# Working through the empty slot tiles first in a mixture-of-experts stage

## The edit

The empty tiles come first: the order constant, by which tile numbers are matched, starts with tiles 14, 13 and 12, and position 3 is the first tile that holds rows. Its gather is issued ahead of the others. Turning the rows, which was done for every tile, now also branches on the expert number, with `pass_by` for an empty tile. VectorE waits for a tile's gather before it adds the residual, ScalarE waits for its own previous copy, and six small matmuls fill three PSUM regions once before the tiles begin.

```diff
+FRONT = 3
...
             pool.wait_ge(source_ready, 1)
+            gather(FRONT)
             for i in range(XS_RING):
-                gather(i)
+                if i != FRONT:
+                    gather(i)
...
             def copy_rows(i):
                 act.wait_ge(xt_ready, i + 1)
+                if i > 0:
+                    act.wait_ge(xt_copied, i)
...
-            def turn_rows(i):
-                pe.wait_ge(xs_in[i % XS_RING], 16 * (i // XS_RING + 1))
-                if i > 0:
-                    pe.wait_ge(xt_copied, i)
-                for k in range(KT):
-                    mm = nc.tensor.transpose(...)
-                mm.then_inc(xt_ready, 1)
+            for b in (XTB, YB, YB + 1):
+                for c in range(D // P):
+                    nc.tensor.matmul(bank[:, b, P * c:P * (c + 1)], ones[:, :], before[:, :], start=True, stop=True,
+                                     skip_group_check=True)
...
+            def turn_rows(i, e):
+                with pe.If(e < E):
+                    pe.wait_ge(xs_in[i % XS_RING], 16 * (i // XS_RING + 1))
+                    if i > 0:
+                        pe.wait_ge(xt_copied, i)
+                    for k in range(KT):
+                        mm = nc.tensor.transpose(...)
+                    mm.then_inc(xt_ready, 1)
+                with pe.If(e > E - 1):
+                    pass_by().then_inc(xt_ready, 1)
 
             def hidden(i, c, e):
-                if c == 0:
-                    pe.wait_ge(xt_copied, i + 1)
                 with pe.If(e < E):
+                    if c == 0:
+                        pe.wait_ge(xt_copied, i + 1)
...
-            turn_rows(0)
+            def expert_of(i):
+                return pe.value_load(expert_int[0:1, i:i + 1], min_val=0, max_val=E)
+
             pe.wait_ge(expert_ready, 1)
             pe.wait_ge(sb["fc_in"], 16 * E)
-            def expert_of(i):
-                return pe.value_load(expert_int[0:1, i:i + 1], min_val=0, max_val=E)
-
+            turn_rows(0, expert_of(0))
...
                 if i < LAST:
-                    turn_rows(i + 1)
+                    turn_rows(i + 1, expert_of(i + 1))
...
             def add_rows(i):
                 dve.wait_ge(y_ready, i + 1)
+                dve.wait_ge(xs_in[i % XS_RING], 16 * (i // XS_RING + 1))
...
-    order = np.arange(SLOT_TILES, dtype=np.float32)
+    order = np.array(list(range(SLOT_TILES - 1, SLOT_TILES - 1 - FRONT, -1)) + list(range(SLOT_TILES - FRONT)),
+                     np.float32)
```

More of the change, by code:

```diff
@@ L1234, in _, with pass_by @@
             mm.then_inc(slots_ready, 1)
-            def turn_rows(i):
-                pe.wait_ge(xs_in[i % XS_RING], 16 * (i // XS_RING + 1))
-                if i > 0:
-                    pe.wait_ge(xt_copied, i)
-                for k in range(KT):
-                    mm = nc.tensor.transpose(bank[:, XTB, P * k:P * (k + 1)], xs[:, i % XS_RING, P * k:P * (k + 1)],
-                                             ident[:, :])
-                mm.then_inc(xt_ready, 1)
+            for b in (XTB, YB, YB + 1):
+                for c in range(D // P):
+                    nc.tensor.matmul(bank[:, b, P * c:P * (c + 1)], ones[:, :], before[:, :], start=True, stop=True,
+                                     skip_group_check=True)
+            def pass_by():
+                return nc.tensor.matmul(bank[:, LGB, 0:E], ones[:, :], ones[:, 0:E], start=True, stop=True,
+                                        skip_group_check=True)
+            def turn_rows(i, e):
[4 more added lines that the diff above has]
+                    for k in range(KT):
+                        mm = nc.tensor.transpose(bank[:, XTB, P * k:P * (k + 1)], xs[:, i % XS_RING, P * k:P * (k + 1)],
+                                                 ident[:, :])
+                    mm.then_inc(xt_ready, 1)
+                with pe.If(e > E - 1):
+                    pass_by().then_inc(xt_ready, 1)
             def hidden(i, c, e):
-                if c == 0:
-                    pe.wait_ge(xt_copied, i + 1)
                 with pe.If(e < E):
+                    if c == 0:
+                        pe.wait_ge(xt_copied, i + 1)
                     if i > 0:
@@ L1257, in hidden @@
                     pass_by().then_inc(h_ready, 1)
-            def pass_by():
-                return nc.tensor.matmul(bank[:, LGB, 0:E], ones[:, :], ones[:, 0:E], start=True, stop=True,
-                                        skip_group_check=True)
             def turn_hidden(i, e):
```

## The computation

```python
x = x + xattn(layernorm(x), ctx, ctx, ...)
x = x + attn(layernorm(x), ...)
# experts, on t = layernorm(x): B, T, D, E = 4, 256, 256, 8; HD = 1024
logits = einsum('btd,ed->bte', t, router_w)
mask = one_hot(argmax(softmax(logits)), E)
h = square(relu(einsum('btd,edh->ebth', t, expert_fc)))
out_e = einsum('ebth,edh->ebtd', h, expert_proj)
x = x + einsum('ebtd,bte->btd', out_e, mask)
```

## Baseline

| | us |
|---|---|
| median of three runs | 1424.86 |
| the profiled execution's own time | 1425.58 |
| its span in the trace | 1423.8 |
| TensorE matmul busy | 1259.8 (88%) |
| ScalarE busy | 1128.5 (79%) |
| VectorE busy | 1051.7 (74%) |
| GpSimd busy | 335.5 (24%) |

### Its profile

One profiled execution on the slowest core, in us unless ns is written; L12 is line 12 of the kernel. 1 busy time (PEld: TensorE's weight loads), 2 busy tenths in 40 slices (PEclk: granted clock), 3 DMA queues, 4 the chain that ended last, 5 costly groups with the idle time before them and its releaser, 6 DMA issues. The chain is left out here.

```text
span 1423.8 us, 33368 instructions
## 1 busy us (share of the span) xinstructions
PE 1259.8 (88%) x9015; PEld 610.0 (43%) x9015; DVE 1051.7 (74%) x1944; ACT 1128.5 (79%) x4586; POOL 335.5 (24%) x365
## 2 busy tenths in 40 slices
PE   5299999989999999999998999998689898985995
PEld 3133333334333334433333433333346555563764
DVE  6188888888888887888888888888654747474223
ACT  1299999999999999999999999999565756461222
POOL 3022222222122221222222222222004224052221
PEclk9599999999999999999999999999999999997998
DMA  6945543545444553435544345434140000143110
GB/s 145 183 79 78 80 74 59 77 65 78 63 73 70 78 74 60 74 59 81 80 63 72 59 73 79 71 59 74 57 190 1 7 7 29 49 165 96 40 35 10
DMA packets 71211, 102.06 MB, mean 72 GB/s; under 512 B 8604, under 2 KB 61473, under 8 KB 68832
## 3 DMA queue, kind: packets, MB, share of 16 engines
q1 hardware_dynamic: 69216, 96.33, 37.2%
q0 software_dynamic: 1920, 4.99, 1.2%
HBM read 44.66 MB, written 4.06 MB: 34 GB/s over the span
## 5 line engine op out<-in xcount | busy, mean ns | idle before, releaser
L320 ACT ACTIVATE pj<-ps,nmax 128x256 f32<-128x256 f32 x2048 | 933.0, 1045 | 54.4 <-DVE nmax L511 54.3
L320 ACT ACTIVATION_READ_ACCUMULATOR pj<-ps,nmax 128x1 f32 x2048 | 870.2, 779 | 0.0
L511 DVE TENSOR_REDUCE nmax<-ps 128x2 f32<-128x512 f32 x1024 | 687.7, 688 | 145.9 <-PE ps L354 138.1
L354 PE MATMUL ps<-q_stacked,ks 96*128 (+1 forms) x2048 | 405.5, 281 | 93.3 <-ACT pj L320 30.1
L354 PEld LDWEIGHTS ps<-q_stacked,ks 96*128 96x128 bf16 x2048 | 134.3, 98 | 483.8 <-ACT pj L320 349.2
L364 PE MATMUL po<-pj,vs 128*32 128x256 f32 x4096 | 324.3, 392 | 4.7 <-POOL vs L280 4.7
L280 POOL TENSOR_TENSOR vs<-pj,inv 128x256 f32<-128x256 f32 x128 | 79.4, 620 | 630.5 <-DVE inv L517 609.0
L338 PE MATMUL pp<-cT,wk 128*128 128x256 f32 x512 | 161.1, 400 | 10.1 <-DMA bv<-bv_dram 9.6
L343 PE MATMUL pp<-wv,cT 128*128 128x256 f32 x512 | 154.8, 385 | 0.0
L364 PEld LDWEIGHTS po<-pj,vs 128*32 128x32 f32 x4096 | 82.5, 108 | 110.7 <-issue 97.9
L728 POOL TENSOR_TENSOR spr<-spr,sinv 128x512 f32<-128x512 f32 x64 | 66.5, 1039 | 188.1 <-DVE sinv L986 188.1
(11 more groups left out here) (154 smaller groups left out, 990.6 us busy)
## 6 DMA issues: line engine op xcount, KB each, us to landing
ks<-kp SPq DMA_DIRECT2D x384, 128.0 KB, 4.4
cT<-ctxT_dram SPq DMA_DIRECT2D x32, 512.0 KB, 3.3
fc<-fc_dram SPq DMA_DIRECT2D x8, 1024.0 KB, 12.5
pj<-pj_dram SPq DMA_DIRECT2D x2, 2048.0 KB, 7.8
q_stacked<-qp SPq DMA_DIRECT2D x12, 256.0 KB, 14.2
pj<-wqkv_dram SPq DMA_DIRECT2D x1, 3072.0 KB, 31.8
pj<-pj_dram SPq DMA_DIRECT2D x1, 3072.0 KB, 9.9
x<-x_dram SPq DMA_DIRECT2D x1, 1024.0 KB, 5.6
```

Of the source, the lines that this page charges most:

```text
L320: last = nc.scalar.activation(pr[:, par, h, :], ps[:, (2 * g + half) % SRING, i, :], ACT.Exp, bias=nmax[:, par, h:h + 1], accum_out=total[ ...
L354: mm = nc.tensor.matmul(ps[:, local % SRING, i, :], ks[:, parity, h, P * (jt % JC):P * (jt % JC + 1)], sb["q"][:, h, bass.ds(q0, T)], star ...
L511: nc.vector.tensor_reduce(nmax[:, jt % 2, 2 * hp:2 * hp + 2], ps[:, local % SRING, :, :], AX.X, ALU.max, negate=True).then_inc(max_ready, 1)
```

## On the chip

Run time went up by 1.0%.

The change makes the kernel slower: 1439.51 us median (four runs, 1438.36 to 1439.99) against 1424.47 us before in the same comparison, a ratio of 1.0104 with a 95% interval of 1.0087 to 1.0122. The profiled execution has a span of 1438.0 us, against 1423.8 before. Of the 14.2 us of span, all but 1.3 us are time in which TensorE does no matmul.

The account below looks back on a forecast made before the run. The prediction took the kernel to be bound by TensorE from 1305 us on. Its terms, -10.6 - 1.1 + 11.7 + 7.2 = +7.2 us, gave about 1432 us, between 1425 and 1438.

Parts of the forecast that it names:

- What leaves the end: At the end: removing passes behind the last full tile saves 10.6 us, a pass step before the last output about 1.1.
- What comes at the front: Before the first full tile's hidden matmuls: fifteen steps with a load, a few without, 16.9 us, 5.2 hidden, delay 11.7.
- What comes in every full tile: Ahead of the row transposes: one more load and branch, 0.65 us showing, 11 times, 7.2 us.
- The strongest way to the other side: On TensorE: the sequencer runs further ahead, extra loads vanish behind queued matmuls, front and end cancel at 1425 us.

## Review

### Why the prediction named the right side and missed the size

The main cause of the measured +15 us is TensorE's sequencer in the full tiles: a register load of the expert number and two branches were put ahead of the row transposes of every tile, for tiles that never need them, and they lengthened the period, from one tile's output to the next, by 1.12 us. With the load and the branches left out for the full tiles alone, and everything else of the change kept, the kernel took 1425.5 us, as before the change; with the load and no branches there 1433.8, with the branches and no load from the third full tile on 1431.1, with both everywhere 1439.5 us.

- *What leaves the end: 10.6 us of passes and 1.1 us ahead of the last output.* Right. From the start of the last output matmuls to the end the span shrank by 10.6 us, and the stretch of the two outputs before them by 1.3. The last output now comes behind a copy of ScalarE and 0.93 us of issue instead of behind a pass.
- *What comes at the front: 16.9 us of passes, 5.2 of them behind the first gather, so +11.7 us.* Right within about a microsecond: it took 18.0 us and the delay was 12.6. The steps of 1.06 us carried over; eleven of the fifteen show 0.87 to 0.98 us of idle issue, three show 0.76, 0.79 and 1.01, and the first began 1.42 us after the expert numbers were there. Four of the steps are new, and not three, as the row transposes of the first full tile are branched too; the count of fifteen holds. Front and end cancel, as the sum had it: with the full tiles freed of load and branches the ratio to before was 1.0006 (0.9996 to 1.0015).
- *What comes in every full tile: one step of about 0.9 us with 0.25 us of transposes to hide behind, 0.65 us eleven times, 7.2 us.* This is the step that failed, by its size; the place was right, for the idle issue stands just there, 0.84 to 1.26 us in a full tile. The term measured 13.8 us: 11.35 in nine periods, which went from 8.06 to 9.32 us, and 2.4 around the first tile. Of these, 12.5 us went when load and branches were left out for the full tiles (1.12 us in each of nine periods and 2.4 around the first tile). Two parts of the price were wrong. First, it was the idle time ahead of a pass, 0.9 us, and not the time from one pass to the next, 1.06 us, or 0.42 us without a load. The 0.17 us of a pass's own matmul do not lengthen its step: in a full tile, where there is no such matmul, the load alone cost 0.62 us, where the two kinds of pass differ by 0.64, and the branches alone 0.40, where a pass without a load takes 0.42. Second, the 0.25 us of transposes hid nothing, as the load showed all but 0.02 us of its 0.64. That cover had been used up: before the change the weight load behind the transposes was already 0.15 to 0.39 us late in some tiles.
- *The forecast time, 1432 us, with 1438 as the upper bound.* The measured 1439.5 lies beyond it, and the nearly doubled term is the reason: with 13.8 in place of 7.2 the same sum gives 13.8 us, or about 1438.5. The front's 12.6 in place of 11.7 us makes up the rest.
- *The strongest way to the other side, that the sequencer runs far enough ahead to hide the load.* It does not as the kernel stands: its lead at this place was already used up before, where the weight load came 0.15 us and more late in some tiles. With the loads cut from five to one in each tile it did run ahead, the period was 7.98 us, and the time 1417.5 us.

The trace of the changed kernel also holds the sequencer's own instructions, which the views above leave out, and they show the same pieces. In the full tiles a register load (`TENSOR_LOAD`) lasts about 0.30 us, and it is 0.65 us from its start to the branch behind the two register instructions that follow it. A compare-and-branch lasts 0.07 us where it goes on into its own block and about 0.21 us where it jumps past it; a full tile has one of each for its row transposes.

The Trainium skill, "Advanced Engine Details and Errata", section "Control Flow Timing", gives about 108 ns for a compare-and-branch. An estimate from that page is 2 x 0.108 = 0.22 us for the two branches of a full tile's row transposes; the runs show 0.40 us a tile, more than the page's figure. The Trainium skill, "DMA: Bandwidth & Descriptors", section "Latency and other measured facts", puts the floor of a `tensor_load` at about 600 ns; here the load with the instructions behind it added 0.62 us a tile, which is near that, while the `TENSOR_LOAD` itself lasts about 0.30 us in the trace, half of it.

Two things stay open. With the full tiles freed, the period was 8.20 us and not the 8.06 of before, about 1.3 us over nine tiles; the second hidden half took 1.78 to 1.98 us there in place of 1.72 to 1.98. The trace offers a candidate that no run isolated: the change moved a wait of the first hidden half into the branch, and the sequencer now has one more wait instruction in each tile, about 0.11 us to the next instruction. And the kernel before with one load in each tile was not tried, so it is not shown that working through the empty tiles first is worth anything by itself.

### What to carry to other kernels

When work is made skippable, count what the skip costs where nothing is skipped: here a load of 0.62 us and branches of 0.40 us in each of the full tiles made nearly the whole loss of 15 us, and with both left out there the kernel took 1425.5 us, as before the change. Price such a step by the time from one pass to the next, and not by the idle time ahead of a pass. Look in the rows for a weight load or matmul that is already a little late on "issue": ahead of it a register load and branches showed in full here. Keep a value that several steps branch on in one register; one load in place of five turned the same change from 1.0104 into 0.9948 of the time before.

### What the runs showed of the hardware

Where the sequencer had no lead, its time nearly added up: 0.62 us a period for the load, 0.40 for the branches, 1.12 for both. The step of a pass with a load showed the same at either clock level of TensorE: 0.89 us of idle issue at a granted clock of 1.00 (before, at 1411 us) and 0.89 us at 0.50 (after, at 1303 us). And TensorE kept the upper clock level from the second full tile on, granted clock 1.00 in the stretch from 1332 to 1416 us, although the sequencer left it idle for about a microsecond in each tile.
